# The last unit's scatter-additions are waited for on SyncE, behind the barrier that ends all engines, instead of on GpSimd ahead of it

## The chip, the core and the metric

The kernel runs on one core of one Trainium2 chip. The metric is the device time of one execution in microseconds. The kernel before was timed in three runs; one more execution was taken by the hardware profiler.

## What is computed

The reference is one transformer block on 4 x 512 tokens of width 256, all in f32:

```
mod = (silu(c) @ wmod).reshape(4, 6, 1, 256);  sa, ca, ga, sb, cb, gb = the six parts
h = layernorm(x) * (1 + ca) + sa
x = x + ga * (tanh(h @ B.T) @ C.T + D * h)                 # attention stand-in, state of 128
h = layernorm(x) * (1 + cb) + sb
logits = h @ gate_w.T;  two of 8 experts for each token, with gates
y = sum over the two of gate * (silu(h @ w1.T) * (h @ w3.T)) @ w2.T     # 256 -> 512 -> 256
return x + gb * y
```

## The kernel before, in words

The first part of the program (some 60 us) makes x after the attention part, stores it to `out`, and routes the tokens. Then the experts run as units over tiles of 128 tokens. `plan` holds 20 units with 36 tiles in all: eight units of one tile (batch 0), then for each expert a unit of three tiles (`LATER_TILES`), with four "packed" units of one tile in between. The last unit of `plan` is expert 7's unit of three tiles. `more` holds further units that run only if the routing filled more than `EXTRA` extra tiles; every engine reads that number from `extra_used` after its work on `plan` and jumps over the code of `more` if they are not wanted.

For each tile TensorE makes y in PSUM, VectorE multiplies it by the gates into `later_y` (the tile `xhat_late`, six buffers), and GpSimd issues an indirect DMA (`add_back`, line 510) that adds the 128 rows of y to their rows of `out` in HBM. GpSimd also issues the indirect DMAs that gather the rows of the tiles (`fetch`, line 498). The descriptors of both kinds are made on GpSimd; the packets go through DMA queue 0.

Two tiles can hold the same token, so two additions can meet in the same row of `out`, and additions of one unit may start only when those of the unit before have landed. `landed(s)` (lines 502 to 505) is that wait: each addition raises the semaphore `y_added[s % 6]` by 16 when it has landed. In the loop over `plan`, lines 543 to 545 wait for the tiles of the unit before. For the last unit nothing follows, and lines 559 and 560 wait for its three tiles at the very end of GpSimd's program.

Of the kernel before, what the change touches and what calls it, by code (L numbers as in the profile page):

```python
# [33 lines left out]
YRING = 6  # L34
# [32 lines left out]
def units():  # L67

    made = []  # L70

    def add(expert, columns, blocks):
        tile = made[-1].tiles[-1] + 1 if made else 0
        step = made[-1].steps[-1] + 1 if made else 0
        made.append(Unit(len(made), expert, range(tile, tile + len(columns)), columns, blocks, step))

    for e in range(E):
        add(e, [e], KI)
    packed = STATIC
    for e in range(E):  # L80
        add(e, [E + q * E + e for q in range(LATER_TILES)], 1)
        if e in PACKED_AFTER:
            add(None, [packed], KI)
            packed += 1
    always = len(made)
    for n in range(EXTRA, EXTRA_MAX):
        add(None, [STATIC + n], KI)
    return made[:always], made[always:]

def build(nc, x_in, bT_in, c_in, dT_in, gw_in, w_in, cond_in, wmod_in, const_in, out):
    ctx = ExitStack()
    with ctx:
# [3 lines left out]
        def sem(name):  # L97
            return ctx.enter_context(nc.semaphore(name))
# [116 lines left out]
        plan, more = units()  # L215
# [145 lines left out]
        y_gated_ready = sem("y_gated_ready")  # L361
        y_added = [sem(f"y_added_to_output{n}") for n in range(YRING)]

        block = ctx.enter_context(nc.Block())

        UNITS = len(plan)

# [95 lines left out]
        def _(pool):  # L463
# [38 lines left out]
            def landed(s):  # L502

                if s >= 0:
                    pool.wait_ge(y_added[s % YRING], 16 * (s // YRING + 1))
# [44 lines left out]
            with pool.If(used > EXTRA):  # L550
# [5 lines left out]
                        landed(s)  # L556
                    add_back(u.tiles[0])
                landed(more[-1].tiles[0])
            for s in plan[-1].tiles:
                landed(s)  # L560

        @block.scalar
        def _(act):
# [468 lines left out]
        def _(dve):  # L1032
# [416 lines left out]
            def gate_any(u):  # L1449
                if u.expert is not None:  # L1450
                    gate_unit(u)
                    return
                at = dve.value_load(extra_gate[0:1, u.packed:u.packed + 1], min_val=2 * D, max_val=HROW - 1)
                r = rows_of_tile(u.tiles[0])
                gate_y(u.tiles[0], r[:, bass.ds(at, 1)], r[:, D:2 * D])
# [18 lines left out]
            with dve.If(used > EXTRA):  # L1474
# [3 lines left out]
                        gate_any(every[u.number - 1])  # L1478
                gate_any(more[-1])

# [44 lines left out]
```

## Time and profile before

| | us |
|---|---|
| three timed runs | 268.79, 270.01, 270.46 (median 270.01) |
| the profiled execution, its own time | 267.9 |
| its span, from the first to the last instruction | 266.1 |

The profiled execution is not one of the three timed runs; its time lies 0.9 us below the lowest of them. The span leaves 1.8 us of its time outside.
### The profile page before, as it was taken

The page shows a single profiled execution, that of the slowest core. Times are in us where ns is not written, and L with a number is a line of the kernel's source. Part 1 is how long each engine was busy: PE and PEld are TensorE (multiplying, and loading weights), DVE is VectorE, ACT ScalarE, POOL GpSimd, SP SyncE. Part 2 cuts the span into 40 slices and gives each one's busy share as a digit, 9 for nine tenths or more (in the row PEclk, how much of TensorE's full clock was granted, in tenths as well). Part 3 has the DMA queues.
Part 4 walks back from the last instruction along what each step waited for, and adds up shares of the span by engine and source line. Part 5 has one row for each costly group of instructions (what it writes and reads, how often), then busy time and mean ns, then how long its engine had stood idle before and what let it go on. Part 6 is the DMA issues. An engine that isn't in the chain of part 4 may idle for free.

```text
span 266.1 us, 3669 instructions
## 1 busy us (share of the span) xinstructions
PE 250.4 (94%) x1306; PEld 185.2 (70%) x1306; DVE 113.3 (43%) x392; ACT 77.0 (29%) x149; POOL 104.9 (39%) x93
## 2 busy tenths in 40 slices
PE   6999999999999999999999999999999999999920
PEld 2467768999899997567667577676586685676710
DVE  2599889999898442122212122122131222122210
ACT  4264777573422230221120221301221202211000
POOL 1112428501153556507707428508247325062060
PEclk9999999999999999999999999999999999999975
DMA  6997999999924365504713606605416406033050
GB/s 231 358 419 256 376 416 414 370 388 404 321 46 50 60 142 117 124 0 46 156 40 39 140 2 77 162 0 59 123 19 112 109 1 102 0 37 42 0 67 0
DMA packets 22477, 38.74 MB, mean 146 GB/s; under 512 B 4276, under 2 KB 17972, under 8 KB 21304
## 3 DMA queue, kind: packets, MB, share of 16 engines
q0 software_dynamic: 7808, 13.23, 27.0%
q1 hardware_dynamic: 14648, 25.25, 25.7%
q8 instruction: 12, 0.20, 0.3%
q14 instruction: 9, 0.07, 0.1%
HBM read 26.85 MB, written 11.61 MB: 145 GB/s over the span
## 4 chain that ended last, share of the span: by engine, by line
PE 80%; DVE 6%; ACT 4%; POOL 2%; issue 2%; DMA 2%; SPq 0%; POOLq 0%; DVEq 0%; ACTq 0%
PE bank L904 37%; PE bank L929 18%; PE bank L941 5%; PE bank L748 3%; PE bank L891 3%; PE bank L916 3%; PE bank L726 2%; DMA wmod<-wmod_in 2%; PE bank L762 2%; POOL out L510 2%; PE bank L768 2%; PE bank L717 1%; PE bank L790 1%; DVE xhat_late L1239 1%; PE bank L734 1%
## 5 line engine op out<-in xcount | busy, mean ns | idle before, releaser
L904 PE MATMUL bank<-work,experts 128*128 128x128 f32 (+1 forms) x512 | 116.4, 381 | 0.0
L904 PEld LDWEIGHTS bank<-work,experts 128*128 128x128 f32 x512 | 77.1, 191 | 29.3 <-ACT work L660 0.3
L510 POOL DMA_INDIRECT out<-xhat_late,row_to x28 | 43.9, 1566 | 78.6 <-DVE xhat_late L1330 72.8
L929 PE MATMUL bank<-experts,x 128*128 128x256 f32 x192 | 42.8, 379 | 0.0
L929 PEld LDWEIGHTS bank<-experts,x 128*128 128x128 f32 x192 | 36.2, 190 | 5.6
L510 POOL DMA_INDIRECT out<-x,row_to x8 | 14.1, 1764 | 31.0 <-DVE x L1330 25.6
L681 ACT ACTIVATE first_slot_hots<-bank 128x384 f32<-128x384 f32 (+1 forms) x22 | 11.4, 520 | 50.6 <-PE bank L904 45.6
L681 ACT ACTIVATE stateT<-bank 128x384 f32<-128x384 f32 (+1 forms) x22 | 11.4, 520 | 50.3 <-PE bank L904 45.3
L1324 DVE TENSOR_TENSOR x<-stateT,bank 128x384 f32<-128x384 f32 x16 | 8.9, 554 | 35.5 <-PE bank L904 33.5
L1324 DVE TENSOR_TENSOR x<-first_slot_hots,bank 128x384 f32<-128x384 f32 x16 | 8.9, 555 | 34.9 <-PE bank L904 34.9
L498 POOL DMA_INDIRECT wmod<-h_gb_comb_rows,row_from x15 | 14.6, 972 | 4.6 <-issue 4.6
L929 PE MATMUL bank<-experts,work 128*128 128x256 f32 x64 | 15.3, 382 | 0.4 <-DVE work L1324 0.4
L1330 DVE SCALAR_TENSOR_TENSOR xhat_late<-bank,wmod 128x256 f32<-128x256 f32 x15 | 7.3, 484 | 19.1 <-PE bank L929 16.6
L498 POOL DMA_INDIRECT mod_all<-h_gb_comb_rows,row_from x13 | 12.9, 991 | 4.0 <-issue 4.0
L941 PE MATMUL bank<-experts,work 128*128 x32 | 14.4, 592 | 0.0
L1330 DVE SCALAR_TENSOR_TENSOR xhat_late<-bank,mod_all 128x256 f32<-128x256 f32 x13 | 6.3, 484 | 16.6 <-PE bank L929 14.2
L929 PEld LDWEIGHTS bank<-experts,work 128*128 128x128 f32 x64 | 11.6, 190 | 2.1 <-DVE work L1324 0.6
L498 POOL DMA_INDIRECT wmod<-batch_normalised_rows,row_from x8 | 8.8, 1103 | 6.9 <-DVE row_from L1213 4.9
L941 PEld LDWEIGHTS bank<-experts,work 128*128 128x128 f32 x32 | 6.1, 190 | 6.8 <-issue 5.7
L471 POOL TENSOR_TENSOR rstd<-var_eps,minus_half 128x4 f32<-128x4 f32 x4 | 4.1, 1018 | 15.7 <-DVE var_eps L1058 15.7
L660 ACT ACTIVATE work<-bank,mod_col 128x128 f32<-128x128 f32 x16 | 6.5, 455 | 10.3 <-PE bank L891 10.3
L762 PE MATMUL bank<-attn_w,work 128*128 128x128 f32 x64 | 8.7, 279 | 0.0
(185 smaller groups left out, 274.5 us busy)
## 6 DMA issues: line engine op xcount, KB each, us to landing
experts<-w_in SPq DMA_DIRECT2D x8, 1024.0 KB, 11.8
experts<-w_in SPq DMA_DIRECT2D x8, 512.0 KB, 11.8
out<-x SPq DMA_DIRECT2D x4, 512.0 KB, 11.5
h_gb_comb_rows<-mod_all SPq DMA_DIRECT2D x4, 512.0 KB, 17.4
wmod<-wmod_in SPq DMA_DIRECT2D x2, 768.0 KB, 5.5
mod_all<-mod_rows SPq DMA_DIRECT2D x1, 1536.0 KB, 6.9
x<-x_in SPq DMA_DIRECT2D x2, 512.0 KB, 5.2
x<-x_in SPq DMA_DIRECT2D x1, 1024.0 KB, 9.4
```

What stands on the lines that cost most here:

```text
L498: pool.indirect_dma_start(to, None, source, bass.IndirectOffsetOnAxis(ap=row_from[:, c:c + 1], axis=0))\
L510: pool.indirect_dma_start(out, bass.IndirectOffsetOnAxis(ap=row_to[:, c:c + 1], axis=0), y_of_tile(s), None, compute_op=ALU.add)\
L681: act.activation(silu[st % 2][:, 0:width], up1_ps[st % 2][:, 0:width], ACT.Silu).then_inc(silu_ready, 1)
L748: last = pe.matmul(state_ps[:, :], bT[:, k * NSTATE:(k + 1) * NSTATE], hT[:, k * SEQ:(k + 1) * SEQ], start=(k == 0), stop=(k == KD - 1))
L762: pe.matmul(o[:, c0:c0 + P], hT[:, k * SEQ + q * P:k * SEQ + (q + 1) * P], diag[:, b * D + k * P:b * D + (k + 1) * P], start=(n == 0 and k ...
L891: last = pe.transpose(to, rows_of_tile(s)[:, k * P:(k + 1) * P], ident)
L904: last = pe.matmul(ps[st % 2][:, n * u.width:(n + 1) * u.width], w[:, c0:c0 + P], rowsT[u.number % 2][:, k * u.width:(k + 1) * u.width], s ...
L916: last = pe.matmul(y_ps[s % 2][:, 0:D], actT(u)[:, k * P:(k + 1) * P], w[:, bass.ds(off + W2 + k * D, D)], start=(k == 0), stop=(k == KI - 1))
L929: last = pe.matmul(y_ps[s % 2][:, 0:D], actT(u)[:, k * u.width + t * P:k * u.width + (t + 1) * P], w[:, c0:c0 + D], start=(k == 0), stop=( ...
L941: last = pe.matmul(ps[st % 2][:, :], rowsT[u.number % 2][:, k * P:(k + 1) * P], w[:, bass.ds(off + m + k * I, I)], start=(k == 0), stop=(k ...
L1324: dve.tensor_tensor(to, silu[st % 2][:, 0:width], up3_ps[st % 2][:, 0:width], ALU.mult).then_inc(act_ready, 1)
L1330: dve.scalar_tensor_tensor(y_of_tile(s), y_ps[s % 2][:, 0:D], gate_col, gb_row, ALU.mult, ALU.mult).then_inc(y_gated_ready, 1)
```

## The change

The `Block` is no longer closed by the outer context but by an `ExitStack` of its own, `engines`, right after the last engine's function. GpSimd's function loses its last loop, the wait for the last unit's tiles. Behind the closed block, so behind the common end of all engines, a function makes SyncE wait for the same three semaphores with the same values.

```diff
-        block = ctx.enter_context(nc.Block())
+        engines = ExitStack()
+        block = engines.enter_context(nc.Block())
...
                     add_back(u.tiles[0])
                 landed(more[-1].tiles[0])
-            for s in plan[-1].tiles:
-                landed(s)
...
+        engines.close()
+
+        def last_tiles_added(sp):
+
+            for s in plan[-1].tiles:
+                sp.wait_ge(y_added[s % YRING], 16 * (s // YRING + 1))
+
+        last_tiles_added(nc.sync)
```

GpSimd's queue before, from the last unit's additions to its last row; the rows left out are the code of `more`, which is jumped over. `y_gated_ready` is VectorE's signal that a tile's y is in `later_y`.

```order
L510 DMA out<-xhat_late,row_to 2176x256 [waits y_gated_ready,y_added_to_output2]
L510 DMA out<-xhat_late,row_to 2176x256 [waits y_gated_ready] x2
L369 TENSOR_LOAD extra_used [waits extra_tile_tables_ready]
L369 ISA x2
L550 COMPARE_AND_BRANCH
...
L550 UNCONDITIONAL_BRANCH [waits y_added_to_output1]
L93 UNCONDITIONAL_BRANCH [waits y_added_to_output5,y_added_to_output4,y_added_to_output3]
```

The last unit's three additions are the first two rows; the three waits for them stand with the last row, the jump to the common end. GpSimd's queue in the changed kernel, at the same place (its lines are one higher):

```order
L511 DMA out<-xhat_late,row_to 2176x256 [waits y_gated_ready,y_added_to_output2]
L511 DMA out<-xhat_late,row_to 2176x256 [waits y_gated_ready] x2
L370 TENSOR_LOAD extra_used [waits extra_tile_tables_ready]
L370 ISA x2
L551 COMPARE_AND_BRANCH
...
L551 UNCONDITIONAL_BRANCH [waits y_added_to_output1]
```

The row with the three waits is gone, and nothing of them is left ahead of GpSimd's DRAIN. SyncE's queue in the changed kernel, its last rows:

```order
L411 DMA h_gb_comb_rows<-work 128x4x256 [waits h2_ready]
L407 DMA out<-x 128x4x256 [waits x1_ready]
L415 DMA h_gb_comb_rows<-combine 128x4x8 [waits combine_weights_ready]
L411 DMA h_gb_comb_rows<-xhat_odd 128x4x256 [waits h2_ready]
L411 DMA h_gb_comb_rows<-xhat_late 128x4x256 [waits h2_ready] x2
L415 DMA h_gb_comb_rows<-combine 128x12x8 [waits combine_weights_ready]
L1480 UNCONDITIONAL_BRANCH
```

The rows are those of before; the three waits come behind the last of them, after the common end, and have no row since no instruction of SyncE follows them. No other engine's queue changes.

## Rows read from the trace of the kernel before

**Rows 1.** The page, part 1: busy us (share of the span) and instructions.
```profile
PE 250.4 (94%) x1306; PEld 185.2 (70%) x1306; DVE 113.3 (43%) x392; ACT 77.0 (29%) x149; POOL 104.9 (39%) x93
```

**Rows 2.** Busy time by stretch: us; each engine; clock; DMA share; GB/s.
```profile
60.00:250.00 190.00, 189.48 (x918) 139.51 (x918) 63.66 (x176) 40.37 (x81) 80.82 (x61) 1.00 0.42 88
250.00:254.40 4.40, 4.35 (x21) 3.48 (x19) 0.98 (x3) 0.00 (x0) 1.91 (x2) 1.00 0.07 7
254.40:257.40 3.00, 0.00 (x0) 0.00 (x0) 0.47 (x1) 0.00 (x0) 2.69 (x2) 0.86 0.72 92
257.40:259.70 2.30, 0.00 (x0) 0.00 (x0) 0.00 (x0) 0.00 (x0) 0.01 (x1) 0.50 0.55 60
259.70:265.90 6.20, 0.00 (x0) 0.00 (x0) 0.00 (x0) 0.00 (x0) 0.00 (x0) 0.50 0.00 0
```

**Rows 3.** The chain of work that ended last, its end: start us, us, what.
```profile
252.19 1.54 POOL out L510
253.72 0.30 issue
254.03 1.39 POOL out L510
...
255.73 0.05 POOLq L550
255.78 0.09 issue
255.87 1.54 POOL out L510
```

**Rows 4.** Line 93, the common end: duration ns min/median/max, first and last start.
```profile
L93 POOLq EVENT_SEMAPHORE  x2: 17/17/17, 265.9 to 266.0; - x2
L93 SPq DRAIN  x1: 123/123/123, 80.2 to 80.2; - x1
...
L93 PEldq DRAIN  x1: 73/73/73, 255.9 to 255.9; - x1
L93 POOLq COMPARE_BRANCH  x1: 38/38/38, 259.8 to 259.8; - x1
L93 POOLq DRAIN  x1: 5951/5951/5951, 259.9 to 259.9; - x1
L93 SPq EVENT_SEMAPHORE  x1: 17/17/17, 266.0 to 266.0; - x1
...
L93 PEldq EVENT_SEMAPHORE  x1: 51/51/51, 266.1 to 266.1; - x1
```

**Rows 5.** Line 505, the wait for landed additions.
```profile
L505 POOLq EVENT_SEMAPHORE  x9: 17/17/43, 110.2 to 259.7; - x9
```

**Rows 6.** DMA issues from 255.8 us on: KB each, us to landing.
```profile
out<-xhat_late,row_to POOLq DMA_INDIRECT x1, 3.8
```

**Rows 7.** Line 1519, the program's start, GpSimd's DRAIN there.
```profile
L1519 POOLq DRAIN  x1: 171/171/171, 0.3 to 0.3; - x1
```

**Rows 8.** GpSimd's indirect DMAs by line: count, busy us, mean ns, idle before.
```profile
L510 POOL DMA_INDIRECT out<-xhat_late,row_to x28 | 43.9, 1566 | 78.6 <-DVE xhat_late L1330 72.8 <-issue 5.8
L498 POOL DMA_INDIRECT wmod<-h_gb_comb_rows,row_from x15 | 14.6, 972 | 4.6 <-issue 4.6
L510 POOL DMA_INDIRECT out<-x,row_to x8 | 14.1, 1764 | 31.0 <-DVE x L1330 25.6 <-DMA out<-x,row_to 5.1 <-issue 0.4
L498 POOL DMA_INDIRECT mod_all<-h_gb_comb_rows,row_from x13 | 12.9, 991 | 4.0 <-issue 4.0
L498 POOL DMA_INDIRECT wmod<-batch_normalised_rows,row_from x8 | 8.8, 1103 | 6.9 <-DVE row_from L1213 4.9 <-issue 1.7 <-ACT xhat_late L593 0.3
```

**Rows 9.** Line 1018, TensorE's branch over the code of `more`.
```profile
L1018 PEldq COMPARE_BRANCH  x1: 3663/3663/3663, 252.1 to 252.1; - x1
```

**Rows 10.** Line 550, GpSimd's branch over the code of `more`.
```profile
L550 POOLq COMPARE_BRANCH  x1: 53/53/53, 255.7 to 255.7; - x1
```

## Prediction

> **What bounds the kernel now.** I read the page's busy shares first. They say that TensorE is busy for 94% of the span [rows 1], and the table by stretch says where the other 6% may lie: from 60 to 250 us TensorE is busy for 189.48 of 190 us, and after 254.4 us it does nothing at all [rows 2]. The change touches only waits at the very end, so nothing up to 254.4 us can move, and the question is only what fills the last 11.7 us of the span, 254.4 to 266.1.
>
> For that I read the chain of waits. It ends with GpSimd's last three scatter-additions, issued at 252.19, 254.03 and 255.87 us, and its last piece is over at 255.87 + 1.54 = 257.41 us [rows 3]. That leaves 8.7 us of the span that the chain doesn't explain, because what stands there is sequencer work that doesn't count as busy. The view of the common end's line fills it: GpSimd jumps to the end at 259.8 us, its DRAIN starts at 259.9 us and takes 5951 ns, and only then, at 265.9 and 266.0 us, come the barrier's two semaphore instructions and the release of the others, the last of them at 266.1 us [rows 4]. The other engines had been there long before: SyncE's DRAIN is at 80.2 us, TensorE's at 255.9 us [rows 4].
>
> What holds GpSimd from 257.41 to 259.9 us is the wait that the change moves. The last addition lands 3.8 us after its issue [rows 6], at 255.87 + 3.8 = 259.67 us, and the last wait of line 505 is recorded at 259.7 us [rows 5]; the rows of these waits are 17 to 43 ns long, so such a row stands at the end of its wait. So the end of this kernel is in series: descriptors to 257.41, packets to 259.67, three waits and a jump to 259.9, DRAIN to 259.9 + 5.95 = 265.85, barrier 0.25 to 266.1.
>
> **The change part by part.** *GpSimd loses three waits and the row that carries them.* Then its DRAIN no longer stands behind the landing but behind the last descriptors. The question of the whole case is what the 5.95 us of that DRAIN are. It can't be waiting for packets: from 259.7 to 265.9 us no DMA moves anything [rows 2]. Nor is it a DRAIN's fixed price: the one at the program's start, with no DMA before it, took 171 ns [rows 7]. Between the two GpSimd has issued 28 + 15 + 8 + 13 + 8 = 72 indirect DMAs [rows 8]; spread over them the DRAIN costs 5951 / 72 = 83 ns each. I read it as GpSimd's own bookkeeping over what it issued. Such work can run while the last packets are still under way: 69 of the 72 have landed or are about to, and the last lands 259.67 - 257.41 = 2.26 us after GpSimd is free, well within 5.95 us.
>
> So the DRAIN's work starts at 257.41 us, where GpSimd has written its last descriptor, and ends at 257.41 + 5.95 = 263.36 us; with 0.25 us of barrier, 263.61.
>
> *The bounds of that start.* The earliest is 255.9 us, when GpSimd's sequencer has left the branch over `more` (255.73 + 0.05, [rows 10]) and could begin beside the descriptor work of the last addition: DRAIN to 261.85. The latest without any new cost is after the landing, 259.67, as now: DRAIN to 265.62. I take 257.41, because the DRAIN at the start is the nearest row: its 171 ns stood behind GpSimd's memsets at 0.3 us, so it behaves as something that waits for GpSimd's own work, and knows nothing of packets.
>
> The Trainium skill (PSUM — Partial Sum Buffer, Engine vs sequencer instructions) says that a drain waits for the engine to go fully idle; if landing counts as idle, the gain is nothing, and if only descriptors count it is the forecast's, and no row of before decides that.
>
> *SyncE gains three waits behind the barrier.* All three are satisfied at 259.67 us, before the barrier at 263.4 opens, so they are passed and not waited for. Nothing is queued behind them on SyncE, and no engine waits for SyncE any more. The price is that of passing them: on GpSimd the same three took from 259.7 to the DRAIN's start at 259.9, 0.2 us with the jump [rows 4, 5]. SyncE gets its release at 266.0, TensorE ends last at 266.1 with 51 ns [rows 4], so half of that is covered: I take 0.1 us, between 0 and 0.2.
>
> *Other covers.* TensorE's branch over `more` takes 3663 ns from 252.1 us [rows 9] and its DRAIN is at 255.9 us; this stays hidden, since GpSimd is not free before 257.41 us.
>
> **The sum**, on the profiled execution: span 266.1 → 257.41 + 5.95 + 0.25 + 0.1 = 263.7, a gain of 2.4 us; its time 267.9 → 265.5. The profiled execution lies 2.1 us below the median of the timed runs, and the change sits in a tail that doesn't depend on what made them slower, so I take the 2.4 us off the median: 270.0 - 2.4 = **267.6 us**, 0.9% faster. A measurement of this kernel can tell about 1% from no change (its three runs are 1.67 us apart, 0.6%), so the forecast lies just inside "within 1%", whose border is 267.3 us.
>
> **Rivals.**
> 1. *The DRAIN waits for the landing itself* (chance 0.18). Then a wait of equal length takes the place of the one removed, 5.95 us follow as before, and the end is 259.67 + 5.95 + 0.25 + 0.1 = 265.97: a gain of 0.1 us, 269.9. For it: in before the DRAIN always stood behind a landing, so nothing shows it starting earlier. Against it: in 171 ns at the start it did no such thing, and a DRAIN whose own wait covers packets has no reason for 5.95 us when there are none.
> 2. *The early start* (chance 0.10): the 5.95 us run from 255.9 beside the last descriptors; end 261.85 + 0.35 = 262.2, a gain of 3.9 us, 266.1. Against it: the DRAIN would have to work while GpSimd is still at an addition.
> 3. *GpSimd arrives late anyway* (chance 0.05). TensorE's branch over `more` took 3663 ns. If GpSimd's jump stalls as long behind its branch, hidden until now by the wait, it reaches the DRAIN at 255.73 + 3.66 = 259.4; end 259.4 + 5.95 + 0.35 = 265.7, a gain of 0.4 us, 269.6. Against it: GpSimd's own branch is recorded with 53 ns [rows 10], and TensorE's stall stands in the branch's own duration. The Trainium skill (Runtime: NRT & Kernel Launch, Instruction fetch mechanics) says that a taken branch whose target isn't among the loaded pages waits for a fetch; TensorE's row agrees, GpSimd's doesn't show it.
> 4. *Slower: the DRAIN makes a second round* (chance 0.09). If it looks over its 72 DMAs once and finds the last three not landed, it may start again, or be slowed by packets still in the queue. This decides if it looks at them before 259.67, within its first 2.26 us. Price, a full second round: 257.41 + 2 x 5.95 + 0.35 = 269.66, 3.6 us longer, 273.6. Against it: with one round over all in order of issue the last three come at the end of the 5.95 us, at about 263 us, when they have landed.
>
> The forecast keeps 0.58.
>
> **How the numbers follow.** The forecast gives 267.6 with the spread of a median of three, about 0.9 us to each side: 266.7 to 268.5. The range must reach from the early start (266.1) to the cases without gain (269.6, 269.9) to hold 8 in 10, and leaves out the slower case and the outer halves of these two: 265.7 to 270.3. Faster by over 1% needs less than 267.3 us: in 0.38 of the forecast's cases (0.22) and nearly all early starts (0.10), 0.32. Slower by over 1% is rival 4 (0.08 with its smaller prices left out). Within 1% is the rest, 0.60.
>
> **What would show it.** GpSimd's DRAIN in the common end should start near 255.9 or 257.4 us instead of 259.9. If it is recorded from 255.9 us, its length tells the cases apart: 7.5 us (to 263.4) is the forecast, 6.0 the early start, 9.7 the wait for the landing, 13 and more the second round. The wait of line 505 at 259.7 us should be gone, the release of the others should come at 263.4 to 263.7, and SyncE's three waits should come right behind it, about 0.1 us long and the last rows of the trace. TensorE's row up to 254.4 us should be the same. The prediction is wrong if the DRAIN's end stays within 0.5 us of 265.85, or if SyncE's waits are recorded much later than the release.

## The result, and the profile after

| | median us | lowest to highest | runs |
|---|---|---|---|
| kernel before | 268.83 | 268.39 to 270.46 | 6 |
| changed kernel | 265.84 | 265.55 to 266.00 | 6 |

The ratio of the changed kernel to the kernel before is 0.9877, with an interval of 0.9852 to 0.9902: 1.2% or 3.0 us (of the medians) faster. A second comparison, in the experiments, gave 0.9928 (0.9903 to 0.9953). Executions of one kernel fall into two groups some 1.4 us apart (of 36 later runs of the kernel before, 28 took 268.0 to 269.0 us and eight took 269.4 to 270.7 us at a lower mean granted clock), and of the runs in the table two of the kernel before, 270.01 and 270.46, have the times of the second group and none of the changed kernel has.

The profiled execution of the changed kernel took 265.91 us with a span of 264.2. Its busy shares are those of before but for the span [rows 1]:

```profile
PE 250.9 (95%) x1306; PEld 185.3 (70%) x1306; DVE 113.4 (43%) x392; ACT 77.0 (29%) x149; POOL 104.2 (39%) x93
```

The table by stretch of the changed kernel, cut as before at the end of the matmuls, of the last descriptors and of the packets [rows 2]; columns: stretch, us, PE, PEld, DVE, ACT, POOL, clock, DMA share, GB/s:

```profile
60.00:250.00 190.00, 189.47 (x920) 139.57 (x920) 63.87 (x176) 40.32 (x81) 80.13 (x61) 1.00 0.43 90
...
254.90:257.90 3.00, 0.00 (x0) 0.00 (x0) 0.48 (x1) 0.00 (x0) 2.69 (x2) 0.93 0.73 87
257.90:260.20 2.30, 0.00 (x0) 0.00 (x0) 0.00 (x0) 0.00 (x0) 0.01 (x1) 0.50 0.61 66
260.20:264.20 4.00, 0.00 (x0) 0.00 (x0) 0.00 (x0) 0.00 (x0) 0.00 (x0) 0.50 0.00 0
```

Up to the end of the matmuls nothing has changed. The empty stretch at the end, with no packet and no busy engine, was 6.2 us and is now 4.0. The end of the chain of waits (start us, us, what) [rows 3] and the landing of the last addition [rows 6]:

```profile
254.53 1.39 POOL out L511
...
256.22 0.05 POOLq L551
256.28 0.10 issue
256.37 1.54 POOL out L511
```

```profile
out<-xhat_late,row_to POOLq DMA_INDIRECT x1, 3.8
```

The last addition is issued 0.5 us later than in the profiled execution of before (256.37 against 255.87; the kernel before has 256.30 in a second profile, below), so the two tails are measured from there: 266.1 - 255.87 = 10.23 us before, 264.2 - 256.37 = 7.82 now. The common end, line 1480 in the changed kernel [rows 4], and SyncE's waits behind it, line 1485:

```profile
L1480 POOLq EVENT_SEMAPHORE  x2: 17/17/17, 263.9 to 264.0; - x2
...
L1480 PEldq DRAIN  x1: 8/8/8, 256.1 to 256.1; - x1
...
L1480 POOLq DRAIN  x1: 7167/7167/7167, 256.7 to 256.7; - x1
L1480 SPq EVENT_SEMAPHORE  x1: 17/17/17, 264.0 to 264.0; - x1
...
L1480 PEldq EVENT_SEMAPHORE  x1: 51/51/51, 264.1 to 264.1; - x1
```

```profile
L1485 SPq EVENT_SEMAPHORE  x2: 17/22/28, 264.1 to 264.2; - x2
```

GpSimd's DRAIN is recorded from 256.7 us, while its last addition is still at work, and ends at 263.87. From 256.37 + 1.54 = 257.91, where GpSimd is free, that is 5.96 us, against 5.95 for the whole DRAIN of before [rows 4]. The landing at 256.37 + 3.8 = 260.2 falls into it, and SyncE's waits, satisfied long before, are the last rows of the trace. The span leaves 265.91 - 264.20 = 1.71 us of the time outside, where it left 1.80 before.

### The profile page after: what moved, and what is told of

It is laid out like the page before. It is cut to its first block, busy times and chain, and to the rows that moved or that the text cites. A ratio compares the mean times of both kernels' runs of the same rounds, so it can differ in the third digit from the quotient of the medians.

```text
span 264.2 us, 3669 instructions
## 1 busy us (share of the span) xinstructions
PE 250.9 (95%) x1306; PEld 185.3 (70%) x1306; DVE 113.4 (43%) x392; ACT 77.0 (29%) x149; POOL 104.2 (39%) x93
## 4 chain that ended last, share of the span: by engine, by line
PE 80%; DVE 6%; ACT 4%; POOL 2%; DMA 2%; issue 2%; SPq 0%; POOLq 0%; DVEq 0%; ACTq 0%
PE bank L903 37%; PE bank L928 18%; PE bank L940 5%; PE bank L747 3%; PE bank L890 3%; PE bank L915 3%; DMA wmod<-wmod_in 2%; PE bank L725 2%; PE bank L761 2%; POOL out L511 2%; PE bank L767 2%; PE bank L716 1%; PE bank L789 1%; DVE xhat_late L1238 1%; PE bank L733 1%
## 5 line engine op out<-in xcount | busy, mean ns | idle before, releaser
L511 POOL DMA_INDIRECT out<-x,row_to x8 | 13.4, 1679 | 31.7 <-DVE x L1329 19.1
L472 POOL TENSOR_TENSOR rstd<-var_eps,minus_half 128x4 f32<-128x4 f32 x4 | 4.1, 1018 | 16.2 <-DVE var_eps L1057 16.2
```

Of the source, the lines that this page charges most:

```text
L511: pool.indirect_dma_start(out, bass.IndirectOffsetOnAxis(ap=row_to[:, c:c + 1], axis=0), y_of_tile(s), None, compute_op=ALU.add)\
```

## The experiments

Two questions were open. Is the gain the tail's 2.4 us or the 3.3 us of the ratio, and if more than the tail, where from? And what are the 5.95 us of the DRAIN: a price per DMA, a fixed price, or a wait? Theory: a price per DMA, which runs beside the landing. Rivals: the others, and a worth of the place behind the barrier itself.

**The kernel before, again** (only a blank line more):

```diff
         block = ctx.enter_context(nc.Block())
+
```

> The kernel before with one blank line added, to see its own spread. The tail from the issue of the last addition to the end of the span was 10.23 us before and 7.82 us with the change, so the tail gives 2.41 us, while the medians of the timed runs lie 2.99 us apart. Theory A (the whole effect is the tail; the rest is spread of the runs of the kernel before, which reached from 268.4 to 270.5): ratio to the kernel before 1.000 within 0.3%, single spans between 266.1 and 268.7 us, the tail 10.2 us. Theory B (the change gives something outside the tail too): spans here stay near 267 us with little spread, and the part up to the last addition is some 0.6 us longer than in the changed kernel.

Measured: 268.59 us, ratio 0.9998 (0.9975 to 1.002), spans 266.3 to 268.0. Its common end:

```profile
L93 POOLq COMPARE_BRANCH  x1: 38/38/38, 260.4 to 260.4; - x1
L93 POOLq DRAIN  x1: 5951/5951/5951, 260.6 to 260.6; - x1
```

The DRAIN took 5951 ns again, to the nanosecond. The tail is 10.49 us (last issue 256.30, end 266.78), 0.26 more than in the first profile, because this landing took longer: the jump that follows it comes 4.1 us behind the issue instead of 3.9. So the wait that the change hides is worth 2.4 us in one execution and 2.7 in another.

**The changed kernel, again:**

```diff
+
         engines.close()
```

> The changed kernel with one blank line added, timed beside the one above. Theory A: 0.991 of the kernel before (2.4 us), tail 7.8 us. Theory B: 0.9877 again (3.3 us) and not 0.991, with the same tail of 7.8 us, so that 0.6 to 0.9 us come from elsewhere.

Measured beside the run above: 266.12 us, ratio 0.9928 (0.9903 to 0.9953), 2.4 us between the medians; tail 7.82 us (last issue 256.28, end 264.1). Neither ratio is the gain alone: three of the seven runs here took 267.2 to 267.4 us, as two of the first six of the kernel before took 270.0 and more. Without such runs on either side, 265.92 stands against 268.51 here, 2.6 us, and 265.84 against 268.65 in the first comparison, 2.8 us, 1.0%. Two kernels below, whose tail differs from the changed kernel's by 0.1 us, gave 0.9913 and 0.9901. Theory B wanted a longer part up to the last addition in the kernel before; that addition is issued at 255.87 and 256.30 us there and at 256.37 and 256.28 in the changed kernel. So the tail's 2.4 to 2.7 us, with the 0.1 us less outside the span, are the effect, and the rest of the first 3.3 us was in the runs of the kernel before.

**Two more DRAINs in GpSimd's idle time:**

```diff
+            DRAINS = (E, len(plan) - 3)
             for u in plan:
...
+                if u.number in DRAINS:
+                    pool.drain()
                 for s in u.tiles:
                     add_back(s)
```

> The changed kernel with two more DRAINs on GpSimd, one ahead of expert 0's unit of three tiles and one ahead of expert 6's, both in idle time of some 10 us. Theory 1 (a DRAIN costs GpSimd about 83 ns for each DMA issued since the last one): the three DRAINs cover 25, 40 and 7 DMAs and take 2.1, 3.3 and 0.6 us of GpSimd's own work; the last one no longer sets the end, SyncE's wait for the landing does, 3.8 us behind the last issue, and the tail falls from 7.8 to about 4.0 us: 262.0 us. Theory 2 (a fixed 5.95 us once there was any DMA): each of the three takes about 6 us, the tail stays 7.8 us, 265.8 us. Theory 3 (a DRAIN waits for the landing as well): as theory 1 in time, but the last DRAIN ends with the landing, 3.8 us behind the last issue, instead of 2.1 us behind it.

Measured: 262.76 us, ratio 0.9791 (0.9765 to 0.9816), tail 4.74 us (last issue 256.41, end 261.15) where 4.0 was expected. The two early DRAINs (line 549), the last one (line 1483), and the issue and the landing of the last addition:

```profile
L549 POOLq DRAIN  x2: 3316/3572/3828, 110.9 to 225.4; - x2
```

```profile
L1483 POOLq DRAIN  x1: 4077/4077/4077, 256.7 to 256.7; - x1
```

```profile
256.41 1.54 POOL out L511
```

```profile
out<-xhat_late,row_to POOLq DMA_INDIRECT x1, 4.1
```

The last gather ahead of each early DRAIN in the timeline (start us, us), and the two gathers' issues with the time to landing:

```profile
110.12 0.95 POOL L499 DMA_INDIRECT wmod<-h_gb_comb_rows,row_from  x1 [0.30 <-issue]
...
223.44 1.01 POOL L499 DMA_INDIRECT mod_all<-h_gb_comb_rows,row_from  x1 [0.30 <-issue]
```

```profile
wmod<-h_gb_comb_rows,row_from POOLq DMA_INDIRECT x1, 3.5
```

```profile
mod_all<-h_gb_comb_rows,row_from POOLq DMA_INDIRECT x1, 3.5
```

The DRAIN at 225.4 us stood behind 40 DMAs, of which the last landed at 223.44 + 3.5 = 226.9, 1.8 us before it ended: 3316 / 40 = 83 ns each, as 5951 / 72 = 83. The last covers only 7, 0.6 us of work, and GpSimd is free at 256.41 + 1.54 = 257.95; yet it ends at 256.74 + 4.08 = 260.82, behind the landing at 256.41 + 4.1 = 260.5. So a DRAIN does both: it pays per DMA, and it waits for those not yet landed. Theories 1 and 3 hold together, and the fixed price is out. One DRAIN fits neither in full. The one at 110.9 us, for 25 DMAs, took 3.83 us, to 114.7. By the price per DMA its work would end at 111.07 + 2.1 = 113.2, and its last gather landed at 110.12 + 3.5 = 113.6. The 1.1 us behind that landing stay open.

**No DRAIN on GpSimd at the end:**

```diff
-        block = engines.enter_context(nc.Block())
+        block = engines.enter_context(nc.Block(no_gpsimd_drain=True))
```

Measured: 262.37 us, ratio 0.9761 (0.9734 to 0.9788). GpSimd's part of the barrier, SyncE's waits, and the last issue in the chain of waits:

```profile
L1480 POOLq EVENT_SEMAPHORE  x2: 17/17/17, 258.0 to 258.1; - x2
```

```profile
L1485 SPq EVENT_SEMAPHORE  x2: 17/22/28, 261.0 to 261.9; - x2
```

```profile
257.68 1.54 POOL out L511
```

The barrier opens at 258.1 us, and now SyncE really waits: its last wait ends at 261.9, with the landing 4.2 us behind the last issue, and the tail is 4.25 us where 4.0 was expected. The time outside the span did not grow (263.23 - 261.9 = 1.3 us), so the DRAIN's work is not pushed out of the span; it is gone. This is the lowest median of the study, 3.7 us below the changed kernel beside it; the interval of the kernel with two early DRAINs overlaps.

**The same for the kernel before,** whose waits stand on GpSimd:

```diff
-        block = ctx.enter_context(nc.Block())
+        block = ctx.enter_context(nc.Block(no_gpsimd_drain=True))
```

> The kernel before, its waits still on GpSimd ahead of the common end, but without GpSimd's DRAIN there. By all that was seen the end is the landing, some 3.8 to 4.2 us behind the last issue, the jump (0.2 us) and the release (0.2 us): tail 4.2 to 4.6 us instead of 10.2, 262.5 to 262.9 us, and at most 0.3 us slower than the changed kernel without a DRAIN. If instead the move of the waits had a worth of its own beside the DRAIN, this kernel stays 2 us or more behind that one.

Measured: 262.63 us, ratio 0.9789 (0.9755 to 0.9822).

```profile
256.40 1.54 POOL out L510
```

```profile
L93 POOLq EVENT_SEMAPHORE  x2: 17/17/17, 260.5 to 260.6; - x2
...
L93 POOLq COMPARE_BRANCH  x1: 38/38/38, 260.3 to 260.3; - x1
```

GpSimd's waits end with the landing, the jump is at 260.3 us, the release at 260.6: tail 4.31 us (last issue 256.40, end 260.71) against 4.25 in the kernel above. The medians are 0.3 us apart, the ratios 0.7 us, and the intervals of the ratios overlap. So without the DRAIN the move of the waits is worth next to nothing in the tail, where it was worth 2.4 us with the DRAIN: there it let the DRAIN begin before the landing.

It may have a small worth of its own outside the span. The profiled execution has 262.59 - 260.71 = 1.88 us outside the span here and 1.30 in the kernel above. With a DRAIN in place the same shows smaller: 1.71 to 1.72 us in the four profiles where SyncE's waits stand behind the barrier, 1.80 to 1.81 in the four where none do. What runs in that time is in no trace, so its cause stays open.

**The waits on SyncE, ahead of the common end:**

```diff
             store_combine(1, BATCH, comb_stored)
+            for s in plan[-1].tiles:
+                sp.wait_ge(y_added[s % YRING], 16 * (s // YRING + 1))
...
-            for s in plan[-1].tiles:
-                landed(s)
```

> The waits on SyncE, but at the end of its own program, ahead of the common end, so that nothing stands behind the barrier. Theory A (all that counts is that GpSimd's DRAIN no longer stands behind the landing): as the changed kernel or 0.1 us less, tail 7.7 us, 0.991 of the kernel before. Rival (the place behind the barrier matters, since SyncE must report before the release): the release waits for the landing and then for something of SyncE's own DRAIN; tail above 8.5 us.

Measured: 265.99 us, ratio 0.9913 (0.9881 to 0.9945), tail 7.73 us (last issue 256.50, end 264.23).

```profile
L93 POOLq DRAIN  x1: 7177/7177/7177, 256.8 to 256.8; - x1
L93 SPq COMPARE_BRANCH  x1: 33/33/33, 260.3 to 260.3; - x1
L93 SPq DRAIN  x1: 7/7/7, 260.5 to 260.5; - x1
```

SyncE waits out the landing and reports at 260.5 us, 3.5 us before GpSimd's DRAIN ends. The place behind the barrier is not needed; off GpSimd's queue is what counts.

**No wait of the kernel's own for the last additions:**

```diff
-        last_tiles_added(nc.sync)
```

> The changed kernel without any wait of the kernel's own for the last three additions; GpSimd's DRAIN alone stands behind them. If SyncE's waits behind the barrier cost what their rows say, the tail falls by 0.1 us, from 7.8 to 7.7 us, and the time by no more than can be told. Rival: the waits cost nothing since TensorE ends last anyway: no change.

Measured: 265.93 us, ratio 0.9901 (0.9865 to 0.9938), tail 7.73 us (last issue 256.45, end 264.18).

```profile
L1480 POOLq DRAIN  x1: 7164/7164/7164, 256.8 to 256.8; - x1
...
L1480 PEldq EVENT_SEMAPHORE  x1: 51/51/51, 264.1 to 264.1; - x1
```

The trace ends with TensorE's release; in the span SyncE's waits cost 7.82 - 7.73 = 0.09 us, as their rows say. The time outside the span is 1.81 us here against 1.72 with the waits, so in the whole time they cost nothing that can be told.

**24 tiny DMAs more,** eight in each of three gaps:

```diff
+            TINY = (E, E + 5, len(plan) - 3)
...
+                if u.number in TINY:
+                    for n in range(8):
+                        k = TINY.index(u.number) * 8 + n
+                        pool.dma_start(tiny[0:16, k * 8:(k + 1) * 8], gw_in[0:16, 0:8]).then_inc(tiny_loaded, 16)
...
+            pool.wait_ge(tiny_loaded, 16 * 24)
```

> The changed kernel with 24 more direct DMAs from GpSimd's queue, of 16 rows of 32 bytes each, in three gaps of its idle time, all landed long before the end. Theory 1a (the DRAIN pays some 83 ns for each DMA issued since the last DRAIN, whatever its size): the DRAIN's own work grows by 24 x 83 = 2.0 us and the tail from 7.8 to 9.8 us. Theory 1b (it pays by descriptor, and an indirect DMA of 128 rows has eight times those of a tiny one): 0.25 us more, tail 8.1 us. Theory 2 (fixed): tail 7.8 us.

Measured: 268.00 us, ratio 0.9986 (0.9964 to 1.0009); the gain is eaten. The tiny DMAs, the DRAIN, and the last issue in the chain:

```profile
L553 POOL DMA_DIRECT2D tiny<-gw_in x24 | 11.8, 512 | 2.8 <-DMA out<-xhat_late,row_to 2.6
```

```profile
L1488 POOLq DRAIN  x1: 9048/9048/9048, 256.9 to 256.9; - x1
```

```profile
256.52 1.54 POOL out L513
```

The DRAIN's own work, from 256.52 + 1.54 = 258.06 to 256.94 + 9.05 = 265.98, is 7.9 us for 96 DMAs, and the tail 9.79 us (last issue 256.52, end 266.31): 1.97 us more for 24 DMAs, 82 ns each. The price is per DMA, not per descriptor or byte.

## Why the prediction was right and where it was wrong

**The mechanism was right in its main steps.** The DRAIN's 5.95 us are work of GpSimd's own at 83 ns for each DMA issued, as read from rows 7 and 8; shown with 40, 72 and 96 DMAs. That this work is bookkeeping is a reading: no trace shows what it does. Its own work begins where GpSimd has written its last descriptor, not at its record's start: the record was forecast to be 7.5 us if it began at 255.9, and is 7.17 from 256.7; counted from the last descriptor it takes 5.96 us in the changed kernel, in its repetition and in both kernels with the waits elsewhere or gone. The landing, 2.26 us behind, is covered. SyncE's waits were taken at 0.1 us and cost 0.09 of the span. The gain of the tail was summed to 2.4 us and is 10.23 - 7.82 = 2.41 between the two profiled executions. One premise was wrong and did no harm: that a DRAIN knows nothing of packets. It waits for DMAs that have not landed, and here the 5.95 us of work cover that wait.

**The step that failed is the last one, from the tail to the time: a gain of 2.4 us, 0.9%, taken off the median of 270.0 and called within 1%.** Measured were 268.83 before and 265.84 after, 3.0 us or 1.2% less, with an interval of 1.0 to 1.5%. The base was too high: that median of three held two runs of 270.0 and more, and the median of six is 268.83. From the profiled execution itself the sum gave 265.5, and 265.91 was measured; from 270.0 it gave 267.6, 1.8 us above the median of 265.84. The prediction noted that the profiled execution lies 2.1 us below the median, and took the median for the kernel all the same. That 265.84 lies beside the 266.1 of the early start is chance, for the DRAIN did not start early.

**The gain itself was taken slightly too small:** the landing, 3.8 us from one execution, was 0.26 longer in the next, so the wait that goes away is 2.3 to 2.5 us and the gain of the tail 2.4 to 2.7. The time outside the span, which the sum left at 1.8 us, fell to 1.7. Without the runs of 267 us and more of the changed kernel and of 269 us and more of the kernel before, the gain is 2.6 to 2.8 us, 1.0%. The forecast called the result within 1%, and the effect lies on that border: the first ratio, 0.9877, is beyond it, the second, 0.9928, within.

**The rivals.** The first (the DRAIN waits for the landing) was half true: a DRAIN does wait for DMAs that have not landed, as the one behind 7 DMAs shows, but in the changed kernel it pays for the 72 meanwhile, so that the wait is not in series. The Trainium skill's rule (PSUM — Partial Sum Buffer, Engine vs sequencer instructions), that a drain waits for the engine to go fully idle, agrees with this if idle is taken to include the DMAs that GpSimd issued. The early start would have ended 5.95 us behind 256.7, at 262.65, and the DRAIN ended at 263.87. GpSimd did not arrive late: its branch is again 53 ns and the DRAIN's record starts 0.4 us behind it. A second round did not come in the changed kernel, although the last two additions were unlanded when the DRAIN began. For the DRAIN behind 25 DMAs, with its open 1.1 us, something of that kind is not ruled out.

**What the prediction did not ask** is whether the DRAIN is needed. It counted 5.95 of the 8.7 idle us as given and weighed only where they stand; leaving the DRAIN out, or paying for most of it in idle time, brings 3.4 to 3.8 us more between the medians.

## What to carry to other kernels

A wait at the end of a kernel should not stand on the engine whose own closing work is the longest; look at the view of the common end's line, because such work is not in the busy shares. If GpSimd issues many DMAs, count them: its closing DRAIN cost some 83 ns for each here, and most of that could be paid in idle stretches by DRAINs there. Leaving the DRAIN out was worth about as much in this kernel, whose DMAs are all waited for anyway; what else the DRAIN may be needed for was not shown. Before taking a gain off a median of three, set the profiled execution's own time beside it: if that lies outside the three, the base is less sure than the gain.

## What the runs showed of the hardware that was not expected

GpSimd's DRAIN took 83 ns for each DMA issued since the last DRAIN: 3316 ns for 40, 5951 for 72, 7.9 us for 96, and as much for a DMA of 16 rows of 32 bytes as for one of 128 rows. It also waits for DMAs that have not landed: behind 7 of them it ended 0.3 us behind the last landing. The one behind 25 took 1.1 us more than both together explain.

The granted clock can dip in the first 40 us. The profile of the changed kernel without the DRAIN shows it in the table by stretch (columns as above):

```profile
32.00:33.00 1.00, 0.66 (x7) 0.43 (x4) 0.93 (x12) 0.68 (x1) 0.88 (x1) 1.00 1.02 434
33.00:34.00 1.00, 0.84 (x1) 0.50 (x2) 0.93 (x10) 0.77 (x2) 0.33 (x2) 0.54 0.95 393
...
35.00:36.50 1.50, 1.50 (x3) 0.49 (x2) 0.02 (x1) 0.00 (x0) 0.00 (x0) 0.50 1.03 437
36.50:38.00 1.50, 1.50 (x18) 1.37 (x17) 0.86 (x6) 1.19 (x4) 0.00 (x0) 1.00 0.96 399
```

From 33 to 36.5 us TensorE was at the lower of its two levels (0.50, 1.2 GHz), after a microsecond in which it was busy for 0.66 us; the last addition was issued at 257.68 us in this run, against 256.28 to 256.41 in the profiles of the three kernels above it. The changed kernel, whose program is the same up to the common end, has no such stretch in its profile; there TensorE was busy for 0.54 us of one of these microseconds and stayed at 1.00:

```profile
33.00:34.00 1.00, 0.54 (x2) 0.30 (x2) 0.93 (x11) 1.00 (x2) 0.64 (x2) 1.00 1.06 451
34.00:35.00 1.00, 1.00 (x4) 0.47 (x3) 0.93 (x8) 0.07 (x1) 0.00 (x0) 1.00 0.90 373
35.00:36.50 1.50, 1.50 (x19) 1.22 (x17) 0.99 (x7) 1.02 (x3) 0.00 (x0) 1.00 1.08 451
```

So the dip falls in some executions and not in others; what decides that was not tried.
